# A graph network's first message pass with its low-bit one-hot in PSUM and edge codes on row strips, and its first node stage on 112 packed partitions

## The edit

In pass 0 `hot_a` moves from a bf16 tile in SBUF to fp32 in PSUM bank 7. The comparison gives up that bank: its eight results use banks 4, 5, 6 and 4 again. The codes of a batch, once 22 partitions by 1024, lie on four strips of 32 partitions, 256 each. Two of the strips are compared before the scatter, and two in the middle of it, when ScalarE has counted the first bank.

N0 is written anew. Its 6272 nodes lie as 7 groups of 896, 16 features each, on 112 partitions. For each group eight products spread the sums (`spread_group`), VectorE multiplies them with features that were loaded sixteen times repeated during pass 0 (`x_reps`), and two halves of weights per chunk accumulate the group into its own 16 rows (`update_group`). The remaining 18 steps run once on two chunks of 512 and 384 columns. The initial sums for pass 1 are moved by transfers instead of two multiplications, and the first four blocks of the adjacency table no longer wait for N0.

```diff
-        codes = [arena[0:BITS, 9 * HE + h * (HE // 2):9 * HE + (h + 1) * (HE // 2)].bitcast(bf16) for h in range(2)]
+        codes = [arena[:, 9 * HE + h * P:9 * HE + (h + 1) * P].bitcast(bf16) for h in range(2)]
...
-        hot_a = sb("hot_a", [P, HT, A8], bf16)
...
+        hot_a = ps[:, 7, 0:HT * A8].rearrange("p (u a) -> p u a", a=A8)
...
         def equal_to(u):
 
-            return ps[:, 4 + u // 2, u % 2 * R * P:(u % 2 + 1) * R * P]
+            return ps[:, (4, 5, 6, 4)[u // R], u % R * R * P:(u % R + 1) * R * P]
...
-                        sp.wait_ge(ten[0].sem, ten[0].at(k - 3, CODED))
+                        sp.wait_ge(ten[0].sem, ten[0].at(k - 3, LATE))
                         sp.wait_ge(vec[0].sem, vec[0].at(k - 2, PROD))
                         sp.dma_start(col[h][:, :], a["ea8"][:, ds(k * HT * 8, HT * 8)]).then_inc(edges_in[h], 16)
-                        sp.dma_start(codes[h], bits[:, ds(k * HE, HE)]).then_inc(codes_in[h], 16)
+                        for g in range(HT // R):
+                            sp.dma_start(codes[h][32 * g:32 * g + BITS, :], bits[:, ds(k * HE + g * R * P, R * P)]
+                                         ).then_inc(codes_in[h], 16)
...
+                    if n == RING:
+                        for c in range(2):
+                            sp.wait_ge(packed["N0"][c], 13)
+                        for g in range(GR):
+                            sp.dma_start(acc[0:16, g * M:(g + 1) * M], t_0[g * 16:(g + 1) * 16, :]).then_inc(sums_open, 16)
...
+            for half in range(2):
+                with sp.Fori(*((1, X_REPEATED[0]), X_REPEATED)[half]) as it:
+                    edge_loads0(it, range(SL))
+                if half == 1:
+                    sp.wait_ge(ends_found, NH // 4 + 1)
+                for i in range(A8):
+                    sp.dma_start(x_reps[half][i * 16:(i + 1) * 16, :],
+                                 a["xT"][half * A8 + i:half * A8 + i + 1, :].to_broadcast([16, NP])).then_inc(x_repeated, 16)
...
+            sp.wait_ge(agg_closed, 1)
+            for g in range(GR):
+                sp.dma_start(x_0[g * 16:(g + 1) * 16, :], a["xT"][:, g * M:(g + 1) * M]).then_inc(old_in, 16)
+                sp.dma_start(dinv_pk[g * 16:(g + 1) * 16, :], norms[0:1, g * M:(g + 1) * M].to_broadcast([16, M])
+                             ).then_inc(old_in, 16)
             cells_done(sp)
-            nodes_done(sp)
...
-            def compare(k, h):
-                for u in range(HT):
-                    g = u // R * R * P
-                    last = mm(equal_to(u), codes[h][:, u * P:(u + 1) * P], codes[h][:, g:g + R * P], start=True, stop=True)
+            def compare(k, h, early):
+                for i in range(R):
+                    for g in (0, 1) if early else (2, 3):
+                        both = codes[h][32 * g:32 * g + BITS, :]
+                        last = mm(equal_to(g * R + i), both[:, i * P:(i + 1) * P], both, start=True, stop=True)
                 last.then_inc(ten[0].sem, 1)
...
-                    pe.wait_ge(codes_in[1 - h], nth(it, b + 1, 16))
+                    pe.wait_ge(codes_in[1 - h], nth(it, b + 1, 16 * HT // R))
                     pe.wait_ge(scl[0].sem, scl[0].at(k - 1, EQ0 + HT - 1))
                     pe.sem_inc(pe_go, 1)
-                    compare(k + 1, 1 - h)
+                    compare(k + 1, 1 - h, True)
                 pe.wait_ge(vec[0].sem, vec[0].at(k, PLACED))
                 pe.sem_inc(pe_go, 1)
                 for u in range(HT):
+                    if u == HT // 2:
+                        if last_batch:
+                            pe.wait_ge(ten[0].sem, ten[0].at(k, LATE - 1))
+                            pe.sem_inc(ten[0].sem, 1)
+                        else:
+                            pe.wait_ge(scl[0].sem, scl[0].at(k, EQ0 + R - 1))
+                            pe.sem_inc(pe_go, 1)
+                            compare(k + 1, 1 - h, False)
                     for half in range(2):
                         for i in range(3):
...
-            def product(name, c, step, F, out, lhsT, rhs):
...
-            pe.wait_ge(agg_in, 2)
-            for c, step in wave("N0"):
-                i, x = c % SETS, xT[:, c * CH:(c + 1) * CH]
-                if step == 1:
...
-                elif step in (3, 6):
-                    wave_wait(pe, "N0", c, step)
-                    half = slice(0, P) if step == 3 else slice(P, 2 * P)
-                    mm(ps[:, 2 * i, :], w["rep_i"][:, half], x, start=True, stop=True)
-                    mm(ps[:, 2 * i + 1, :], w["rep_h"][:, half], a_0[i][0:16, :], start=True, stop=True
-                       ).then_inc(wave_sem[i], 1)
...
+            def spread_group(g):
+                if g >= 2:
+                    pe.wait_ge(y_made, g - 1)
+                for a8 in range(A8):
+                    last = mm(ps[:, 1 + 3 * (g % 2) + a8 // 4, a8 % 4 * PK:(a8 % 4 + 1) * PK],
+                              lin_wide[:, a8, :],
+                              agg[:, g * PK:(g + 1) * PK], start=True, stop=True)
+                last.then_inc(spread_out, 1)
+
+            def update_group(g):
+                pe.wait_ge(y_made, g + 1)
+                for c in range(2):
+                    for half in range(2):
+                        last = mm(bank(c, 3), upd_wide[:, half, (GR - 1 - g) * 16:(GR - 1 - g) * 16 + PK],
+                                  y_0[g % 2][half][:, pcs(c)], start=g == half == 0, stop=g == GR - 1 and half == 1)
+                    if g == GR - 1:
+                        last.then_inc(packed["N0"][c], 1)
+                if g < GR - 1:
+                    last.then_inc(y_added, 1)
+
+            pe.wait_ge(agg_in, 1)
+            pe.wait_ge(lin_open, 1)
+            pe.sem_inc(pe_go, 1)
+            spread_group(0)
+            spread_group(1)
+            pe.wait_ge(positions, 4)
+            pe.wait_ge(upd_open, 3)
+            for g in range(GR):
+                update_group(g)
+                if g + 2 < GR:
+                    spread_group(g + 2)
+            pe.wait_ge(old_in, 16 * GR * 4)
+            packed_one("N0", 3, 0, lin_pk, u_0)
+            packed_norm("N0", 6, t_0, u_0)
+            packed_rows("N0", 14, t_0)
...
             def count_equals(k, h):
                 for u in range(HT):
+                    if u in (0, HT // 2):
+                        act.wait_ge(ten[0].sem, ten[0].at(k - 1, CODED if u == 0 else LATE))
                     act.wait_ge(scl[0].sem, scl[0].at(k - 1, EQ0 + u - 2))
                     act_fn(junk[u % 2], equal_to(u), ACT.Relu, bias=not_all[:, :],
                            accum_out=equals[h][:, u:u + 1]).then_inc(scl[0].sem, 1)
...
                 if not last_batch:
-                    act.wait_ge(ten[0].sem, ten[0].at(k, CODED))
                     count_equals(k + 1, 1 - h)
...
+            nc.vector.tensor_copy(lin_wide.rearrange("p a (i h) -> p a i h", i=A8),
+                                  lin8[:, :].rearrange("p (a h) -> p a h", a=A8).unsqueeze(2).to_broadcast([P, A8, A8, 16])
+                                  ).then_inc(lin_open, 1)
+            nc.vector.memset(invdeg[0:PK, 4 * M:4 * M + 9 * PK + 8], 0.0).then_inc(diag_open, 1)
+            nc.vector.memset(upd_wide, 0.0).then_inc(upd_open, 1)
+            dve.wait_ge(upd_open, 1)
+            for half in range(2):
+                nc.vector.tensor_copy(upd_wide[:, half, PK - 16:PK], w["upd_tp"][:, half * 16:(half + 1) * 16]
+                                      ).then_inc(upd_open, 1)
+            dve.wait_ge(x_repeated, 16 * 2 * A8)
+            for g in range(GR):
+                dve.wait_ge(spread_out, g + 1)
+                if g >= 2:
+                    dve.wait_ge(y_added, g - 1)
+                first_bank = 1 + 3 * (g % 2)
+                for half in range(2):
+                    by_bank = lambda x: x.rearrange("p (b q a) -> p q b a", q=2, a=4)
+                    for q in range(2):
+                        last = tt(by_bank(y_0[g % 2][half])[:, q, :, :], by_bank(x_reps[half][:, g * M:(g + 1) * M])[:, q, :, :],
+                                  ps[:, first_bank + q, 0:4 * PK].rearrange("p (a b) -> p b a", a=4), ALU.mult)
+                last.then_inc(y_made, 1)
...
+            dve.wait_ge(old_in, 16 * GR * 4)
+            for c in range(2):
+                dve.wait_ge(*after("N0", c, 4))
+                stt(t_0[:, pcs(c)], bank(c, 0), 0.25, x_0[:, pcs(c)], ALU.mult, ALU.add).then_inc(packed["N0"][c], 1)
+            packed_two("N0", 5, t_0, t_0, x_0, ALU.add)
+            packed_norm("N0", 6, t_0, u_0)
+            packed_two("N0", 13, t_0, x_pk, dinv_pk, ALU.mult)
...
-            tt(acc[0:16, 0:2 * T], xT[:, 0:2 * T], dinv[0:16, 0:2 * T], ALU.mult).then_inc(sums_open, 1)
-            cells_done(dve)
-            tt(acc[0:16, 2 * T:], xT[:, 2 * T:], dinv[0:16, 2 * T:], ALU.mult).then_inc(sums_open, 1)
-            dve.wait_ge(sums_open, 2)
```

(146 more changed lines are left out.)

96 lines of the change are left out of this document (9 added, 87 removed).

## The computation

```python
x_j = node_features[col]
m = jnp.einsum('ei,ej,ijh->eh', x_j, edge_attr_e3nn, W_msg_tp) * norm_msg_tp
m = jax.nn.silu(m)
m = m @ W_msg_lin * norm_lin
agg = jax.ops.segment_sum(m, row, num_segments=n_nodes)
u = jnp.einsum('ni,nh,ihk->nk', node_features, agg, W_upd_tp) * norm_upd_tp
u = jax.nn.silu(u)
u = u @ W_upd_lin * norm_lin
return node_features + u
...
x = _layernorm(x + _L0_gnn_ref(x, edge_attr_8, node_vec1, ...), axis=-1)
```

## Where the time went without the edit

| what | value |
|---|---|
| time, median of three | 11230.42 us |
| profiled execution, its own time | 11143.04 us |
| span in its trace | 11141.0 us |
| busy: TensorE, VectorE, ScalarE, GpSimd | 82%, 57%, 33%, 44% |
| mean granted TensorE clock | 0.855 |
| granted clock from 1000 to 3000 us, inside pass 0 | 0.89 |
| placement (128x1024, bf16, line 1792), 606 of them | 1218 ns each |
| comparison of a batch (8 products of 22x128 by 22x256) at full clock | 1.04 us |
| accumulation products of a batch | 48 |

### Profiler output for the unedited kernel

The page is one execution under the profiler, slowest core; times in us unless marked ns, Lnnn a source line. Parts: engine busy times, 40 slices in busy tenths (PEclk is TensorE's granted clock), DMA queues, the critical chain, the costliest instruction groups (busy, mean ns, idle before and its releaser), DMA issues.

```text
span 11141.0 us, 199970 instructions
## 1 busy us (share of the span) xinstructions
PE 9086.6 (82%) x68085; PEld 6305.0 (57%) x68089; DVE 6379.8 (57%) x13539; ACT 3716.5 (33%) x10806; POOL 4895.9 (44%) x4703
## 2 busy tenths in 40 slices
PE   0688888988886899984788888678888876888888
PEld 0355555555543787873555555456666654666665
DVE  2577677667654223222344444367777765777777
ACT  4244333323321001000344444334444433444444
POOL 1566666666640000001555555355555525555552
PEclk9899899888985799995788888788888888888888
DMA  9422232222214987896222222111111111111111
GB/s 312 162 82 81 82 88 80 81 74 80 77 42 152 352 299 265 310 332 260 53 62 63 62 61 63 49 37 41 41 41 41 41 34 34 41 41 40 41 41 33
DMA packets 894189, 1162.35 MB, mean 104 GB/s; under 512 B 238585, under 2 KB 782747, under 8 KB 893231
## 3 DMA queue, kind: packets, MB, share of 16 engines
q1 hardware_dynamic: 699724, 1078.21, 29.6%
q0 software_dynamic: 150336, 28.94, 3.2%
q10 hardware_dynamic: 43426, 45.70, 1.3%
HBM read 1018.20 MB, written 133.22 MB: 103 GB/s over the span
## 4 chain that ended last, share of the span: by engine, by line
PE 66%; issue 13%; DVE 9%; another core or an unknown queue 4%; SPq 3%; DMA 3%; ACT 1%; DVEq 0%; PEld 0%; ACTq 0%; PEldq 0%
PE ps L832 16%; PE ps L952 14%; PE ps L1022 8%; PE ps L821 7%; PE ps L842 4%; PE ps L910 4%; PE ps L1159 3%; DMA arena<-adj 3%; SPq L692 2%; PE ps L917 2%; DVE msg L2186 2%; PE ps L1039 1%; DVE dinv L1621 1%; PE ps L1155 1%
## 5 line engine op out<-in xcount | busy, mean ns | idle before, releaser
L778 POOL DMA_INDIRECT arena<-tab,x_all x3030 | 2954.3, 975 | 4779.3 <-DMA tab<-stage 2253.4
L796 POOL DMA_INDIRECT adj<-acc x1616 | 1887.9, 1168 | 1056.7 <-DVE acc L1837 521.7
L1229 ACT ACTIVATE wide<-ps,not_all 128x256 bf16<-128x256 f32 x1616 | 741.0, 484 | 1835.4 <-PE ps L917 976.7
L832 PE MATMUL ps<-dinv,acc 128*128 128x384 bf16 x5454 | 1222.1, 392 | 125.8 <-issue 79.4
L832 PE MATMUL ps<-invdeg,acc 128*128 128x384 bf16 x5454 | 1187.3, 384 | 115.1 <-issue 114.7
L842 PE MATMUL ps<-x_all,dinv 128*128 128x16 f32 x3636 | 593.1, 290 | 638.5 <-issue 506.6
L1630 DVE SCALAR_TENSOR_TENSOR dinv<-x_all,ps 128x384 f32<-128x384 f16 x606 | 368.8, 609 | 1131.8 <-remote 826.1
L832 PEld LDWEIGHTS ps<-dinv,acc 128*128 128x128 bf16 x5454 | 625.5, 119 | 687.6 <-issue 485.0
L842 PEld LDWEIGHTS ps<-x_all,dinv 128*128 128x128 f32 x3636 | 542.6, 223 | 821.9 <-issue 652.5
L1415 ACT ACTIVATE arena<-w_iota,rel 128x128 f32<-128x128 f32 x3232 | 988.1, 388 | 13.1
L832 PEld LDWEIGHTS ps<-invdeg,acc 128*128 128x128 bf16 x5454 | 613.5, 117 | 648.3 <-issue 432.0
(11 more groups left out here) (359 smaller groups left out, 14485.6 us busy)
## 6 DMA issues: line engine op xcount, KB each, us to landing
arena<-adj SPq DMA_DIRECT2D x588, 896.0 KB, 5.9
x_all<-src_parts SPq DMA_DIRECT2D x606, 192.0 KB
arena<-rels SPq DMA_DIRECT2D x202, 512.0 KB
arena<-tab SPq DMA_DIRECT2D x1616, 64.0 KB
adj<-zero SPq DMA_DIRECT2D x28, 3136.0 KB
arena<-rT SPq DMA_DIRECT2D x404, 128.0 KB
arena<-tab,x_all POOLq DMA_INDIRECT x3030
adj<-acc POOLq DMA_INDIRECT x1616
```

Source lines behind the costliest of these rows:

```text
L778: pool.indirect_dma_start(G[b][:, u, :], None, TABLE[PHASES[p]], bass.IndirectOffsetOnAxis(ap=idx[:, t:t + 1], axis=0)).then_inc(gathered[ ...
L796: pool.indirect_dma_start(adj_cells, bass.IndirectOffsetOnAxis(ap=pair[:, t, 0:1], axis=0), pair16[:, t, 2:3], None).then_inc(celled[g], 16)
L832: mm(picked_rows, x8[:, b, i, :], hot8[j % 2][:, b, :], start=b == i == 0, stop=False)
L1229: act_fn(junk[u % 2], equal_to(u), ACT.Relu, bias=not_all[:, :], accum_out=equals[h][:, u:u + 1]).then_inc(scl[0].sem, 1)
```

## Forecast, written ahead of the run

Pass 0, paced by TensorE while its clock is high, and N0 in series were taken to count in full; 145 us from N0, 15 from loads and initial sums and 40 from pass 0 took 11230 to 11030 us, range 10870 to 11180.

## On the chip

New time over old: 1.0252, so slower.

The changed kernel takes 11486.56 us (median of 8 runs, 11462.17 to 11499.22); the kernel before, over eight runs of its own, 11207.07 (11167.43 to 11232.58). The ratio is 1.0252, 95% interval 1.0232 to 1.0272: slower by 2.5%.

A forecast was written before the change was run, and what follows sets the result against it.

The forecast's parts named there:

- the size of this loop: Pass 0, scatter start to end of placement: SiLU starts after about 6.6 us, then 6.0 us, 12.7 us at full clock.
- Batches under 12.7 us grow, throttled ones shrink by about 1 us: Pass 0: short batches lengthen, those at lower clock shorten; put at -40 us with a wide margin.
- strongest way to slower: Pass 0: late count stretches all 202 batches by 1.5 us, 300 us, about 11370 us; slower by over 1% had chance 0.08.
- The row strips may halve the comparison, 0.5 us a batch: Pass 0, TensorE: codes on row strips may halve the 1.04 us comparison, saving 0.5 us per batch.
- No faster placement: Pass 0, VectorE: no gain from PSUM, 1222 ns for a multiplication there against 1218 for placement from SBUF.
- N0's saving of 145 us: Node stage behind pass 0: 249 us falls to about 105, seven groups at 10 us plus 35 for packed steps.
- The 15 us set beside it for earlier loads of blocks: Around N0: earlier block loads and initial sums made by DMA give perhaps 15 us more.
- stretches of lower clock: Pass 0, TensorE: the mean batch is 14.4 us, against 10.8 at high clock, because lower-clock stretches come in between.

## Looking back

### Why the prediction was wrong

**Main cause.** The second half of a batch's comparison now lies in the middle of the scatter (the 48 products that add the batch before to the table), and ScalarE counts it in front of SiLU in its queue. That closes a loop from one batch to the next: half a scatter, late comparison, count, SiLU, placement, next scatter. It took 17.2 us on average. TensorE waited it out, idle for 4.1 us ahead of each scatter instead of 0.25, and a batch took 17.2 us instead of 14.4. With the late count alone moved behind the cutting of the message, all else of the change kept, the traced pass 0 took 3038.3 us instead of 3473.2, so that 435 of the 542 us it had lost came back, and the kernel took 11024.63 us instead of 11486.56. But the loop is that long only together with the one-hot in PSUM: with the one-hot alone put back in SBUF and the loop kept, it took 15.2 us and pass 0 3075.6 us, and 398 us came back (one run, 11063.79 us).

**The step that failed** is the size of this loop. The prediction saw it and put it at 12.7 us at full clock: SiLU 6.6 us after the scatter's start, and 6.0 us to the end of placement. The second term was right (6.09 measured). The first measured 10.92: the late comparison starts after 5.94 us and takes 0.39, the count begins 2.18 us after it and reaches SiLU 2.41 us after that. At full clock and with prompt signals the sum is nearly what was measured: in the changed kernel with GpSimd's scatters held until after pass 0, 76 of 201 batches had both, 53 of them took 12.6 us and 23 took 13.6. Two things had not been priced:

- TensorE waits, and then runs slowly. In a batch of the changed kernel the first 12 products after a wait of 4.61 us took 3.73 us, 1.26 columns a ns (12 x 392 / 3730), near the lower of its two levels (1.2 GHz); with the late count behind the message the first 12 took 2.16, 2.18 a ns. The granted clock in the first three us of a scatter, averaged over all batches, was 0.58, 0.54 and 0.56 in the changed kernel, and 0.98 or more with the late count behind the message. With the scatters held, the scatter's first half took 4.07 us where the clock stayed full, 5.6 to 5.8 where it fell, and 5.1 on average over a mean loop of 14.2 us.
- The signal from TensorE to ScalarE had been taken as prompt. It took 2.18 us on average while GpSimd scattered the counts, and 0.12 us in the same kernel with those scatters held. That run's loop is 2.9 us shorter (14.2 against 17.2): 2.1 of them are the signal, and most of the rest is the scatter's first half, slower behind a longer wait.

**"Batches under 12.7 us grow, throttled ones shrink by about 1 us", netted to -40 us** for pass 0, failed with it. The traced pass 0 grew by 542 us. From one scatter's start to the next, the batches of the kernel before had a median of 12.8 us, with one in twenty over 22.4; those of the changed kernel had a median of 16.7, with one in twenty over 19.6. The longest did shrink, but most grew, by about 4 us. The sentence on the strongest way to slower named this very loop, but with 1.5 us a batch (11370 us); it measured 2.7 (541.9/202), and had been given a chance of 0.08.

**"The row strips may halve the comparison, 0.5 us a batch"** held only where GpSimd stood still: with its scatters held until after pass 0, a batch took 10.75 us with strips and 11.24 without, the one-hot in SBUF and all of the comparison ahead of the scatter in both. With the scatters beside pass 0 the same two kernels took 15.36 and 14.54 us a batch: there the strips, with their four loads of codes instead of one, cost 0.8 us a batch, and 145 us in all (11112.59 against 10967.74). Why is open.

**"No faster placement"** held: 1218 ns with the one-hot in SBUF and in PSUM. The Trainium skill, in "VectorE: DVE Perf Modes", section "The perf-mode tier table", gives a two-tensor operation with any PSUM operand the plain rate; the trace agrees, and the operation in SBUF, with a broadcast one-hot, ran no faster either. What the PSUM place did change is GpSimd: from 1000 to 3000 us its scatter took 1170 ns before, 1165 with the old pass 0 and the new N0, and 990 in the changed kernel. The Trainium skill, in "SBUF — State Buffer", section "Who interferes with whom", says that a VectorE instruction with two SBUF inputs contends with a GpSimd instruction that reads SBUF; the three numbers agree with it. But with the one-hot alone put back in SBUF the scatter took 1080 ns, about half the way, and 1156 with all of the comparison ahead of the scatter too; so the one-hot's place is at most part of the reason, and no run shows that port contention is it.

**N0's saving of 145 us** was right in kind and too small: it measured 199 us in the two traces, and 210 us with the new N0 run on the old pass 0. A group cost 4.8 us instead of the estimated 10, at a granted clock of 0.93 where the old N0 had 0.62: the estimate had carried the old stage's clock into the new one. The 15 us set beside it for earlier loads of blocks were not measured apart.

**What stays open.** The count's place and the one-hot's place make the loss together, and undoing either takes most of it away. With the one-hot in SBUF the signal took 0.89 us instead of 2.18 and the granted clock in the scatter's first us was 0.76 instead of 0.58; why its place changes when TensorE's signals arrive was not settled. Nor was it shown that the loop costs anything with the one-hot in SBUF: with all of the comparison ahead of the scatter on top of that, and so no loop, the kernel took 11112.59 us, no less than 11063.79. The 107 us by which pass 0 stayed above the kernel before with the late count moved were not taken apart.

### What to carry to other kernels

When work is split and its second half moved into the middle of the next step, follow the in-order queue of every engine that consumes it: what stands behind that consumer now starts no sooner than the middle, and the loop thus closed has to be added up term by term, with the wait for the signal and the lower clock after a wait in it, and compared with the steps one by one, not with their mean: here a mean of 14.4 us hid a median of 12.8. The short steps grow to the length of the loop. When a sparse stage is rewritten as a denser one, do not price its products at the old stage's clock: N0 had 0.62 before and 0.93 after.

### What the hardware showed that was not expected

While GpSimd issues its indirect scatters, TensorE's signals reach the other engines late: in the changed kernel 2.18 us on average (5% to 95%: 0.12 to 4.69) from the modelled end of the late comparison to the count, and 0.12 us with the scatters held. The times at which the trace has the semaphores rise show the same without the count. In the changed kernel from 1000 to 2000 us, rises from TensorE come in runs of three or more, 0.076 us apart, that begin 1.4 to 1.6 us after the end of the last of a batch's eight scatters (55 runs, 5% to 95%); with the scatters held there is no such run, and each rise stands 0.014 to 0.02 us behind the end of a product. Of the other engines the rises on record (not all are, while GpSimd scatters) stand about 0.01 us behind an instruction's end, VectorE's and ScalarE's alike, with the scatters running too: it is TensorE's signals that come late. With the old pass 0 and the new N0, holding the scatters alone changed this stretch so (windows of 1000 us: us, busy us of PE, PEld, DVE, ACT and POOL, PEclk, DMA, GB/s; first with the scatters running):

```profile
1000.00:2000.00 1000.00, 849.91 (x4842) 522.68 (x4843) 667.19 (x1219) 322.99 (x1306) 623.05 (x538) 0.88 0.33 83
```

```profile
1000.00:2000.00 1000.00, 970.61 (x6375) 642.97 (x6374) 867.52 (x1597) 407.44 (x1691) 0.00 (x0) 0.98 0.38 107
```

TensorE does 6375 matmuls instead of 4842, busy for 97% of the time instead of 85%, at a granted clock of 0.98 instead of 0.88, and a batch falls from 14.5 us to 11.2 (from 15.4 to 10.8 with strips). So the 14.4 us batch of the kernel before, read in the prediction as stretches of lower clock, is owed largely to the scatters beside it: with the same pass 0 and the scatters held, both TensorE's pauses and most of the lower clock are gone. What in a scatter delays the signals, its instruction or its transfers, was not tried.
